# Expert weights held in thirty buffers, row loads in pairs, two accumulators in place of three

## The chip, the cores and the metric

The kernel runs on one core of one Trainium2 chip. The metric is the time of one execution on the device, in microseconds, as the median of several runs. A hardware profile of one execution stands beside it.

## The reference

A layer of a transformer in fp32 over x of 8 sequences with 256 tokens of 256 values (2048 tokens):

```python
# attention: 16 heads of 16 for q, one head for k and v, rotary positions with a scale, causal
x = x + attention(layernorm(x))            # w_q 256x256, w_kv 32x256, w_proj 256x256, bias
# mixture of experts: 64 experts, top 8 of each token
h = layernorm(x)                           # 2048 x 256
probs = softmax(h @ router_weight.T)       # 2048 x 64
top_v, top_i = top_k(probs, 8)             # not normalised again
for e in range(64):
    gate, up = split(h @ gate_up_proj[e].T)          # 128 and 128
    y = (silu(gate) * up) @ down_proj[e].T           # 256
    out += comb[:, e, None] * y                      # comb: top_v where e was chosen, else 0
x = x + out
```

So every token goes to 8 of 64 experts, and an expert gets 256 tokens on average.

## The kernel before

**Two phases.** Phase 1 runs over the B = 8 sequences (batches). For each it computes attention in twelve steps (`U = 12`), and beside the twelve steps of batch i it runs `stage1` of batch i + 1 (projection and rotary positions) and `stage3` of batch i - 1 (output projection, second norm, router, top 8, and the slots of the rows). `run_phase1` writes this order out once for all engines; each engine fills in its own part of a step. `ahead` is for loads two batches ahead and `root` for the reciprocal root of the variance and for work that is tied to a step. Batches 0, 1, 6 and 7 are written out, and batches 2 to 5 are two turns of a loop (L244) whose semaphore values are computed in registers.

**Dispatch.** In step 11 of `stage3` POOL (GpSimd) issues 16 indirect DMAs per batch (L443): each writes 128 rows of `row_sb` (normalised token, token number, 64 router probabilities: 321 values, 1284 bytes) to the DRAM tensor `rows`, at the places given by `slot_ix`. Each expert has a region of its own there, with 256 rows of padding ahead, which SP clears during phase 1 (L364).

**Experts.** Phase 2 (`run_phase2`) goes over the 64 experts, each with the last 256 rows of its region (two tiles of 128). Experts with more rows have overflow tiles of 128 rows each, 25 in this run, which come after the 64 (`extra`); what they are stands in `table`. For expert n every engine does `load(n)`, `up(n - 1)` and `down(n - 2)`:

- SP loads the rows into `xt[:, j]` (L393) and the weights, 384 KB, into `w_sb[:, j]` (L397, L309), with j = n mod 8 (`NB = 8` buffers). The row load waits until the adds of the expert eight back have landed (`added[j]`), the weight load until its down projection is done. The weights of the first eight experts are loaded after phase 1 (L368). A partition gets row p and row 128 + p, two pieces of 1284 bytes (`rows_of`). For overflow tiles ACT issues six of eight weight loads, four tiles ahead (L581), and SP two.
- TensorE transposes the rows (L948), multiplies by gate and up weights (L957) and by the down weights (L968). ACT applies silu (L586), DVE multiplies (L792) and scales by the router's probability into `y` (L798, ACT L593).
- POOL adds the 128 rows of each tile of `y` to an accumulator in DRAM with an accumulating indirect DMA (L462), at the token numbers in the rows.

**Accumulators.** Adds to one accumulator must not be in flight together if they may name the same token. So there are three: `out` itself, which holds the attention's result, and `acc1` and `acc2`, which SP clears at the start (L337). `ACC_OF` gives the accumulator of each buffer and `LAST_ADD` how many experts back the last add to the same one was: 5, 3, 3, 3, 3, 3, 2, 2 for buffers 0 to 7. POOL waits for that add to have landed (L459), then issues its own two. Adds to different accumulators overlap.

**End.** When all adds have landed, POOL adds `acc1` and then `acc2` to `out` with accumulating DMAs of 1 MB, a half of the tokens at a time. The add of `acc2` to a half waits for that of `acc1` (L472 to L481).

**Order.** Each engine goes through its own instructions in order and waits on semaphores. SP's DMAs share one queue (q1), POOL's are on q0, ACT's on q10; all run on the same 16 DMA engines. `keep_warm` (L813) gives TensorE matmuls without use while it waits.

Of the kernel before, what the change touches and what calls it, by code (L numbers as in the profile page):

```python
# [8 lines left out]
F32 = mybir.dt.float32  # L9
# [52 lines left out]

def moe_block(nc, x, wqkv, wproj, bproj, wrouter, wexpert, cos_t, sin_t, consts, out, rows, acc1, acc2):
    acc = (out, acc1, acc2)
    with ExitStack() as ctx:
# [77 lines left out]

        w_sb = sb("w_sb", [P, NB, WCOLS])
        xt = sb("xt", [P, NB, NT, ROW])
# [3 lines left out]
        hid = sb("hid", [P, 2, SLOTS])  # L149
        y = sb("y", [P, NB, NT, D])  # L150

# [59 lines left out]
        def run_phase1(eng, score=nothing, turn=nothing, weigh=nothing, stage3=nothing, stage1=nothing,  # L211
# [45 lines left out]
        def run_phase2(eng, load=nothing, up=nothing, down=nothing):  # L257
# [3 lines left out]

            def main(m, q, j):

                if not isinstance(m, int) or m < E:
                    load(m, q, j, NT, m, None, n_over)
                if not isinstance(m, int) or 1 <= m <= E:
                    up(m - 1, q if j >= 1 else q - 1, (j - 1) % NB, NT)
                if not isinstance(m, int) or 2 <= m:
                    down(m - 2, q if j >= 2 else q - 1, (j - 2) % NB, NT)
# [36 lines left out]


        def load_weights(eng, e, j):
            eng.dma_start(w_sb[:, j, :], wexpert[bass.ds(e * P, P), :]).then_inc(w_loaded[j], 16)  # L309

        @block.sync
        def _(sp):
# [44 lines left out]
            def root(i, h, par, s):  # L357
                if s == 5 and h is not None:

                    wait(sp, x2_ready, i - 1)  # L360
                    sp.dma_start(xb[:, par, :, :], rows_of(x, i * S, NT)).then_inc(ld_xb[par], 16)
                if 0 <= s < E // B and h is not None:

                    sp.dma_start(rows_of(rows, (i * (E // B) + s) * REGION, NT), zeros[:]).then_inc(zero_stored, 16)  # L364

            run_phase1(sp, stage3=stage3, ahead=ahead, root=root)

            for e in range(NB):  # L368
                load_weights(sp, e, e)
            sp.wait_ge(table_ready, 1)  # L370

            def load(n, q, j, nsub, e, extra_no, n_over):

                own_weights = not (isinstance(n, int) and n < NB)
                if e is None:
                    own_weights = j in SP_LOADS or isinstance(n, int) and n < E + AHEAD
                if e is None and own_weights:
                    e = sp.value_load(table[0:1, bass.ds(extra_no + OV_E, 1)], min_val=0, max_val=E - 1)
# [6 lines left out]
                if isinstance(n, int) and n == 0:  # L385

                    for p in range(2):
                        for t in range(NT):
                            sp.wait_ge(sent[p][t], B // 2 * TOPK * 16)
                    sp.wait_ge(zero_stored, (2 * ((T + PAD) // PAD) + 1 + E) * 16)  # L390
# [12 lines left out]
        def _(pool):  # L403
# [45 lines left out]
            for par in range(2):  # L449
                pool.wait_ge(x2_stored[par], B // 2 * 16 + 16)  # L450
            pool.wait_ge(zero_stored, (2 * ((T + PAD) // PAD) + 1 + E) * 16)
# [31 lines left out]

        @block.scalar
        def _(act):
# [81 lines left out]
            def load(n, q, j, nsub, e, extra_no, n_over):  # L567
# [7 lines left out]
                if extra_no is not None and ahead_j not in SP_LOADS:  # L575
                    with act.If(n_over > extra_no + AHEAD):
# [3 lines left out]
                        wait(act, down_ready, n + (AHEAD - NB + 1))  # L580
                        load_weights(act, e, ahead_j)  # L581

# [221 lines left out]
        def _(pe):  # L804
# [146 lines left out]
            def up(n, q, j, nsub):  # L951
                pe.wait_ge(w_loaded[j], q * 16 + 16)
                pe.wait_ge(xtT_ready, n + 1)
                wait(pe, hid_ready, n - 1)
                for gu in range(2):
                    for c in range(2):
                        last = mm(psG[j % 2][:, gu * SLOTS:gu * SLOTS + nsub * P],  # L957
                                  w_sb[:, j, c * 2 * F + gu * F:c * 2 * F + (gu + 1) * F],
                                  xtT[:, j % 2, c, 0:nsub * P], start=(c == 0), stop=(c == 1))
                last.then_inc(gu_ready, 1)  # L960

            def down(n, q, j, nsub):
                pe.wait_ge(hid_ready, n + 1)

                wait(pe, y_dve, n - 1)
                wait(pe, y_act, n - 1 if nsub == NT else E)
                for a in range(nsub):
                    last = mm(psY[a][j % 2][:, 0:D], hid[:, j % 2, a * P:(a + 1) * P],  # L968
                              w_sb[:, j, 4 * F:4 * F + D], start=True, stop=True)
                last.then_inc(down_ready, 1)  # L970
# [62 lines left out]
```

## Time and profile before

| | us |
|---|---|
| median of 3 runs | 720.16 (718.87 to 720.78) |
| span of the profiled execution | 717.5 |
| TensorE busy | 585.2 (82%) |
| POOL busy | 395.0 (55%) |
| VectorE, ScalarE busy | 285.4, 285.8 (40% each) |
| DMA engines | 100% busy or near it from about 380 us to 670 us |
| HBM traffic | 70.08 MB read, 73.40 MB written |

All that follows on the kernel before rests on that one profiled execution. Its times count from the first instruction. Busy times of an engine are added up over the whole span and so mix attention, where one engine can be the limit, with the expert stage, where another is; each stage has to be read by itself. TensorE's granted clock is full for most of the span and drops to half in short stretches.

### The profile page before, as it was taken

Reading aid. Unit: us, or ns where it says so; the run is one execution under the profiler, and the core shown is the slowest. Engines: PE = TensorE matmul, PEld = TensorE weight load, DVE = VectorE, ACT = ScalarE, POOL = GpSimd, SP = SyncE. Lnnn points to the kernel's source line nnn. Section 1 sums busy time; section 2 is a strip of 40 time slices with the busy share of each in tenths; the row PEclk is TensorE's granted clock in tenths of the full one; section 3 lists DMA queues with packets and bytes.
Section 4 is the critical chain, followed back from the end, with each engine's and each line's share of the span. In section 5 each row is a group of like instructions: output and inputs, shape, how many; then the busy total and the mean of one; then the engine's idle time right before and its main releaser. Section 6 shows DMA issues by size and latency. Waiting matters only on the chain.

```text
span 717.5 us, 13017 instructions
## 1 busy us (share of the span) xinstructions
PE 585.2 (82%) x3245; PEld 443.8 (62%) x3245; DVE 285.4 (40%) x910; ACT 285.8 (40%) x711; POOL 395.0 (55%) x336
## 2 busy tenths in 40 slices
PE   6899999999999999895279897879788798676800
PEld 3577776767676766673158776757666586455600
DVE  3365656565747565644103222232232233132400
ACT  2564747464655645432014343334333243122200
POOL 1110172736364542626627787787878878765630
PEclk9999999999999987987589999999999999899965
DMA  9911446363727270603767999999999999999867
GB/s 296 335 28 54 138 154 187 140 200 110 227 101 222 93 232 37 214 30 139 271 193 139 245 264 237 278 242 265 241 259 262 241 279 240 245 264 231 199 100 162
DMA packets 93368, 139.77 MB, mean 195 GB/s; under 512 B 9489, under 2 KB 77329, under 8 KB 92817
## 3 DMA queue, kind: packets, MB, share of 16 engines
q1 hardware_dynamic: 62416, 88.12, 39.1%
q0 software_dynamic: 28752, 45.30, 31.0%
q10 hardware_dynamic: 2160, 5.90, 2.3%
q8 instruction: 16, 0.26, 0.2%
q14 instruction: 24, 0.19, 0.1%
HBM read 70.08 MB, written 73.40 MB: 200 GB/s over the span
## 4 chain that ended last, share of the span: by engine, by line
PE 36%; DMA 23%; issue 14%; POOL 10%; DVE 9%; DVEq 3%; ACT 2%; SPq 1%; POOLq 1%; ACTq 0%
DMA acc<-y,xt 9%; PE psS L834 8%; PE psO L862 7%; DMA xt<-rows 7%; POOL acc L462 5%; DMA out_dram<-y,xt 5%; PE psT L848 4%; PE psS L957 3%; PE psC L903 2%; DVE neg_max L615 2%; POOL rows L443 2%; POOL out_dram L462 2%; DMA out_dram<-acc 2%; PE psC L821 1%; PE psS L813 1%
## 5 line engine op out<-in xcount | busy, mean ns | idle before, releaser
L462 POOL DMA_INDIRECT acc<-y,xt x114 | 177.3, 1555 | 58.2 <-issue 28.6
L443 POOL DMA_INDIRECT rows<-row_sb,slot_ix x128 | 123.5, 965 | 116.3 <-DVE slot_ix L742 69.2
L957 PE MATMUL psS<-xtT,w_sb 128*128 128x256 f32 (+1 forms) x712 | 156.9, 366 | 0.7 <-issue 0.3
L497 ACT ACTIVATE probs<-psS,neg_max 128x128 f32<-128x128 f32 (+1 forms) x256 | 90.4, 421 | 115.3 <-DVE neg_max L615 112.4
L957 PEld LDWEIGHTS psS<-xtT,w_sb 128*128 128x128 f32 x712 | 123.2, 202 | 14.8 <-issue 3.1
L834 PE MATMUL psS<-kbd,qT 128*128 128x512 f32 x192 | 105.7, 633 | 2.2 <-ACT kbd L539 2.2
L792 DVE TENSOR_TENSOR hid<-gate,psS 128x256 f32<-128x256 f32 (+1 forms) x89 | 34.1, 383 | 181.9 <-ACT gate L586 177.9
L615 DVE TENSOR_REDUCE neg_max<-psS 128x2 f32<-128x512 f32 (+1 forms) x96 | 66.3, 691 | 76.2 <-PE psS L837 75.4
L862 PEld LDWEIGHTS psO<-v,pT 128*128 128x128 f32 x768 | 94.9, 195 | 1.2 <-issue 0.5
L862 PE MATMUL psO<-v,pT 128*128 128x17 f32 x768 | 95.2, 257 | 0.2 <-DVE attn L634 0.2
L848 PEld LDWEIGHTS psT<-consts_sb,probs 128*128 128x128 f32 x384 | 45.9, 144 | 49.3 <-ACT probs L497 26.2
L462 POOL DMA_INDIRECT out_dram<-y,xt x39 | 60.7, 1557 | 27.7 <-DVE y L798 15.3
L586 ACT ACTIVATE gate<-psS 128x256 f32<-128x256 f32 (+1 forms) x89 | 31.5, 354 | 103.8 <-PE psS L957 92.3
L848 PE MATMUL psT<-consts_sb,probs 128*128 128x128 f32 x384 | 60.4, 281 | 7.6 <-ACT probs L497 7.5
L423 POOL TENSOR_TENSOR qk<-rot_a,rot_b 128x272 f32<-128x272 f32 x16 | 12.2, 764 | 92.8 <-DVE rot_b L693 92.7
L968 PE MATMUL psT<-w_sb,hid 128*128 128x256 f32 x178 | 55.6, 395 | 0.6 <-DVE hid L792 0.5
L571 ACT COPY xtT<-psA 128x512 f32<-128x512 f32 (+1 forms) x45 | 23.6, 524 | 63.9 <-PE psA L948 63.5
L948 PE MATMUL psB<-consts_sb,xt 128*128 128x128 f32 x152 | 26.8, 294 | 26.9 <-DMA xt<-rows 26.8
L948 PE MATMUL psA<-consts_sb,xt 128*128 128x128 f32 x154 | 26.3, 287 | 27.3 <-DMA xt<-rows 27.2
L798 DVE TENSOR_SCALAR y<-psT,pcol 128x256 f32<-128x256 f32 x89 | 43.0, 483 | 3.6 <-PE psT L968 1.2
L948 PEld LDWEIGHTS psA<-consts_sb,xt 128*128 128x128 f32 x154 | 17.1, 142 | 41.5 <-DMA xt<-rows 28.5
L948 PEld LDWEIGHTS psB<-consts_sb,xt 128*128 128x128 f32 x152 | 17.4, 145 | 40.5 <-DMA xt<-rows 32.3
(133 smaller groups left out, 677.4 us busy)
## 6 DMA issues: line engine op xcount, KB each, us to landing
w_sb<-wexpert SPq DMA_DIRECT2D x74, 384.0 KB, 5.3
rows<-zeros SPq DMA_DIRECT2D x64, 321.0 KB
xt<-rows SPq DMA_DIRECT2D x64, 321.0 KB, 4.4
w_sb<-wexpert ACTq DMA_DIRECT2D x15, 384.0 KB, 5.3
acc<-zeros SPq DMA_DIRECT2D x18, 256.0 KB
out_dram<-acc POOLq DMA_DIRECT2D x4, 1024.0 KB, 9.5
xt<-rows SPq DMA_DIRECT2D x25, 160.5 KB, 4.2
x_sb<-x SPq DMA_DIRECT2D x8, 256.0 KB, 3.3
```

The costliest lines, as they stand in the source:

```text
L443: nc.gpsimd.indirect_dma_start(rows, bass.IndirectOffsetOnAxis(ap=slot_ix[:, par, t, k:k + 1], axis=0), row_sb[:, par, t, :], None).then_i ...
L462: nc.gpsimd.indirect_dma_start(acc[ACC_OF[j]], bass.IndirectOffsetOnAxis(ap=xt[:, j, a, ID:ID + 1].bitcast(U32), axis=0), y[:, j, a, :], N ...
L497: last = nc.scalar.activation(probs[:, u % 2, k * nk:(k + 1) * nk], psS[u % 2][:, k * nk:(k + 1) * nk], ACT.Exp, bias=neg_max[:, u % 2, k: ...
L615: v.reduce_max(neg_max[:, u % 2, 0:nh], psS[u % 2][:].rearrange("p (h k) -> p h k", h=nh), AX.X, negate=True).then_inc(max_ready, 1)
L792: v.tensor_tensor(hid[:, j % 2, 0:nsub * P], gate[:, j % 2, 0:nsub * P], psG[j % 2][:, SLOTS:SLOTS + nsub * P], ALU.mult).then_inc(hid_rea ...
L798: v.tensor_scalar(y[:, j, 0, :], psY[0][j % 2][:, 0:D], pcol[:, j, 0:1], None, ALU.mult).then_inc(y_dve, 1)
L834: mm(psS[u % 2][:].rearrange("p (h k) -> p h k", h=nh), qT[:, par, h0 // G, t * P:(t + 1) * P], kbd[:, par, g0:g0 + nh, 0:nk], start=True, ...
L848: last = tp(psT[u % 2][:, k * P:(k + 1) * P], probs[:, u % 2, k * P:(k + 1) * P], ident)
L862: last = mm(psO[:, (h0 + k) * VW:(h0 + k + 1) * VW], pT[:, u % 2, block_no * P:(block_no + 1) * P], v1[:, par, kt, :], start=(kt == 0), st ...
L948: last = tp(psX[j % 2][:, c * S + a * P:c * S + (a + 1) * P], xt[:, j, a, c * P:(c + 1) * P], ident)
L957: last = mm(psG[j % 2][:, gu * SLOTS:gu * SLOTS + nsub * P], w_sb[:, j, c * 2 * F + gu * F:c * 2 * F + (gu + 1) * F], xtT[:, j % 2, c, 0:n ...
L968: last = mm(psY[a][j % 2][:, 0:D], hid[:, j % 2, a * P:(a + 1) * P], w_sb[:, j, 4 * F:4 * F + D], start=True, stop=True)
```

## The change

- The weight buffer has `NW = 30` places in place of 8. Experts 0 to 29 are loaded during phase 1, five per batch in batches 0 to 5, in steps 7 to 11 (`root` of SP). Expert n - 8 + 30 is loaded when SP comes to expert n, for n from 8 to 41. The eight loads after phase 1 go. Overflow tiles use places 4 to 11 (`XW = 4`) as they used the eight before.
- `xt` is loaded by `in_pairs`: partition p gets rows 2p and 2p + 1, one piece of 2568 bytes. The expert's arithmetic is by rows, and each row brings its token number, so their order is free.
- Two accumulators, `out` and `acc1`, taken in turn: each add waits for the one two experts back (`back = NACC`). `acc2` is neither cleared nor added at the end, where one accumulating DMA per half is left.
- `y` has no buffer of its own and uses that of `kbd`, which only phase 1 needs.
- Both loops whose trip count is fixed are written out: batches 2 to 5 of phase 1, and experts 8 to 63 of phase 2. The loop over overflow tiles stays.

```diff
@@ constants
-ACC_OF = (0, 1, 2, 0, 1, 2, 1, 2)
-LAST_ADD = [next(k for k in range(1, NB + 1) if ACC_OF[(j - k) % NB] == a) for j, a in enumerate(ACC_OF)]
+NW = 30
+XW = 4
+XW_USES = sum(e % NW == XW for e in range(E))
+NACC = 2
+W_PER_BATCH = 5
@@ buffers
-        w_sb = sb("w_sb", [P, NB, WCOLS])
+        w_sb = sb("w_sb", [P, NW, WCOLS])
...
-        y = sb("y", [P, NB, NT, D])
+        y = kbd[:].rearrange("p b g n -> p (b g n)").rearrange("p (j t n) -> p j t n", j=NB, t=NT)
...
-        w_loaded = [sem(f"w_loaded{j}") for j in range(NB)]
+        w_loaded = [sem(f"w_loaded{j}") for j in range(NW)]
@@ run_phase1
-            with eng.Fori(1, (B - 2) // 2) as it:
-                batch((it * 2, it, 0))
-                batch((it * 2 + 1, it, 1))
+            for i in range(2, B - 2):
+                batch((i, i // 2, i % 2))
@@ run_phase2
-            for m in range(NB):
-                main(m, 0, m)
-            with eng.Fori(1, E // NB) as q:
-                for j in range(NB):
-                    main(q * NB + j, q, j)
-            for m in range(E, E + 2):
-                main(m, m // NB, m % NB)
+            for m in range(E + 2):
+                if m < E:
+                    load(m, m // NB, m % NB, NT, m, None, n_over)
+                if 1 <= m <= E:
+                    up(m - 1, (m - 1) // NB, (m - 1) % NB, NT)
+                if 2 <= m:
+                    down(m - 2, (m - 2) // NB, (m - 2) % NB, NT)
@@ helpers
+        def weights_of(n, q, j, nsub):
+
+            if nsub == NT:
+                return n % NW, (n // NW + 1) * 16
+            return XW + j, (q - E // NB) * 16 + (XW_USES + 1) * 16
...
+        def in_pairs(dram, r0, n):
+            return dram[bass.ds(r0, n * P), :].rearrange("(p a) n -> p a n", p=P)
@@ SP
-                for k in (1, 2):
+                for k in range(1, NACC):
                     sp.dma_start(rows_of(acc[k], a * PAD, NT), zeros[:, :, 0:D]).then_inc(zero_stored, 16)
...
+                if s >= U - W_PER_BATCH and h is not None:
+                    e = i * W_PER_BATCH + s - (U - W_PER_BATCH)
+                    if e < NW:
+                        load_weights(sp, e, e)
 
             run_phase1(sp, stage3=stage3, ahead=ahead, root=root)
 
-            for e in range(NB):
-                load_weights(sp, e, e)
             sp.wait_ge(table_ready, 1)
...
-                sp.dma_start(xt[:, j, 0:nsub, :], rows_of(rows, r0, nsub)).then_inc(x_loaded[j], 16)
+                sp.dma_start(xt[:, j, 0:nsub, :], in_pairs(rows, r0, nsub)).then_inc(x_loaded[j], 16)
                 if own_weights:
 
                     wait(sp, down_ready, n - (NB - 1))
-                    load_weights(sp, e, j)
+                    load_weights(sp, e, XW + j)
+                if nsub == NT and n >= NB and n - NB + NW < E:
+
+                    wait(sp, down_ready, n - (NB - 1))
+                    load_weights(sp, n - NB + NW, (n - NB + NW) % NW)
@@ POOL
-                back = LAST_ADD[j]
+                back = NACC
...
-                        acc[ACC_OF[j]], bass.IndirectOffsetOnAxis(ap=xt[:, j, a, ID:ID + 1].bitcast(U32), axis=0),
+                        acc[j % NACC], bass.IndirectOffsetOnAxis(ap=xt[:, j, a, ID:ID + 1].bitcast(U32), axis=0),
...
-            for a in (1, 2):
-                for half in range(2):
-                    tokens = slice(half * T // 2, (half + 1) * T // 2)
-                    if a == 2:
-
-                        pool.wait_ge(summed[half], 16)
-                    pool.dma_start(out[tokens, :], acc[a][tokens, :], accum_op=ALU.add,
-                                   max_dma_last_dim=8192).then_inc(summed[half], 16)
             for half in range(2):
-                pool.wait_ge(summed[half], 2 * 16)
+                tokens = slice(half * T // 2, (half + 1) * T // 2)
+                pool.dma_start(out[tokens, :], acc1[tokens, :], accum_op=ALU.add,
+                               max_dma_last_dim=8192).then_inc(summed[half], 16)
+            for half in range(2):
+                pool.wait_ge(summed[half], 16)
```

ACT's weight loads for overflow tiles go to `XW + ahead_j`, and TensorE takes the place of the weights and the count to wait for from `weights_of`.

## Rows read from the trace of the kernel before

**Rows 1.** Busy time by stage: start:end, length, engines, PEclk, DMA share, GB/s
```profile
core 0: us, PE busy (x) PEld busy (x) DVE busy (x) ACT busy (x) POOL busy (x), PEclk, DMA share, GB/s
57.00:94.00 37.00, 35.77 (x229) 26.93 (x229) 22.93 (x75) 22.10 (x61) 7.69 (x9) 1.00 0.36 107
378.00:625.00 247.00, 207.87 (x1032) 169.79 (x1030) 68.65 (x197) 91.18 (x194) 199.11 (x128) 0.98 1.03 248
625.00:672.00 47.00, 35.15 (x204) 26.72 (x204) 15.20 (x51) 11.05 (x34) 28.28 (x19) 0.93 0.96 247
```

**Rows 2.** POOL in order of time: start, length, instruction, idle time before it
```profile
377.95 1.61 POOL L462 DMA_INDIRECT out_dram<-y,xt  x1 [14.70 <-DVE y L798]
...
392.90 1.56 POOL L462 DMA_INDIRECT acc<-y,xt  x1 [0.30 <-issue]
...
401.21 1.55 POOL L462 DMA_INDIRECT acc<-y,xt  x1 [1.17 <-DMA acc<-y,xt]
...
578.00 1.56 POOL L462 DMA_INDIRECT acc<-y,xt  x1 [0.30 <-issue]
...
586.21 1.55 POOL L462 DMA_INDIRECT acc<-y,xt  x1 [1.07 <-DMA acc<-y,xt]
...
625.12 1.55 POOL L462 DMA_INDIRECT out_dram<-y,xt  x1 [0.30 <-issue]
...
671.68 1.55 POOL L462 DMA_INDIRECT acc<-y,xt  x1 [1.33 <-DVE y L798]
...
685.58 1.55 POOL L462 DMA_INDIRECT out_dram<-y,xt  x1 [0.30 <-issue]
```

**Rows 3.** The chain that ended last, around 460 us: start, length, what
```profile
456.82 5.82 DMA acc<-y,xt
462.68 0.75 issue
```

**Rows 4.** Line 462, scatter issue to landing: 400 to 610, 624 to 671, 671 to 690
```profile
DMA to landing us min/median/max: 4.1/5.6/7.5
...
DMA to landing us min/median/max: 3.8/5.8/7.1
...
DMA to landing us min/median/max: 3.7/3.8/3.9
```

**Rows 5.** Waits of 0 to 57 us, the only ones for a DMA (second as long)
```profile
PEld psS L813 <- DMA consts_sb<-consts: 5.3, 1, 5.3
```

**Rows 6.** SP's issues in order of time: clears of accumulators, weights after phase 1
```profile
5.45 13.97 SPq L337 DMA_DIRECT2D acc<-zeros  x18
...
339.30 4.77 SPq L309 DMA_DIRECT2D w_sb<-wexpert  x8
```

**Rows 7.** DMA queues, 400 to 610 us: packets, MB, share of 16 engines
```profile
DMA packets 38232, 53.61 MB, mean 255 GB/s; under 512 B 3493, under 2 KB 31195, under 8 KB 38229
...
q1 hardware_dynamic: 22601, 39.35, 58.3%
```

**Rows 8.** TensorE in order of time: first projection matmul (L878) during batches 0, 1, 5
```profile
56.85 0.73 PE L878 MATMUL psB<-wqkv_sb,xnT 128*128 128x288 f32 x2
...
93.54 0.97 PE L878 MATMUL psB<-wqkv_sb,xnT 128*128 128x288 f32 x3
...
242.58 0.73 PE L878 MATMUL psB<-wqkv_sb,xnT 128*128 128x288 f32 x2
```

**Rows 9.** POOL in order of time: second of the last 16 row scatters
```profile
344.57 0.96 POOL L443 DMA_INDIRECT rows<-row_sb,slot_ix  x1 [1.88 <-issue]
345.84 0.96 POOL L443 DMA_INDIRECT rows<-row_sb,slot_ix  x1 [0.30 <-issue]
```

**Rows 10.** The end of the chain: first round of adding the accumulators
```profile
691.85 12.49 DMA out_dram<-acc
```

**Rows 11.** Line 478, adding the accumulators: duration, first and last start; landing
```profile
L478 POOL DMA_DIRECT2D out_dram<-acc x4: 814/859/1190, 691.3 to 704.6; - x4
...
DMA to landing us min/median/max: 8.2/9.5/12.5
```

More of the change, by code:

```diff
@@ L60, in wait, with moe_block @@
     eng.wait_ge(sem, value)
-def moe_block(nc, x, wqkv, wproj, bproj, wrouter, wexpert, cos_t, sin_t, consts, out, rows, acc1, acc2):
-    acc = (out, acc1, acc2)
+def moe_block(nc, x, wqkv, wproj, bproj, wrouter, wexpert, cos_t, sin_t, consts, out, rows, acc1):
+    acc = (out, acc1)
     with ExitStack() as ctx:
@@ L260, in run_phase2 @@
             n_over = eng.value_load(table[0:1, N_OVER:N_OVER + 1], min_val=0, max_val=OVER)
[L262 to L269, printed above, removed]
-            for m in range(NB):
-                main(m, 0, m)
-            with eng.Fori(1, E // NB) as q:
-                for j in range(NB):
-                    main(q * NB + j, q, j)
-            for m in range(E, E + 2):
-                main(m, m // NB, m % NB)
+            for m in range(E + 2):
[5 more added lines that the diff above has]
+                    down(m - 2, (m - 2) // NB, (m - 2) % NB, NT)
             def extra(m, q, j):
@@ L364, in root @@
                     sp.dma_start(rows_of(rows, (i * (E // B) + s) * REGION, NT), zeros[:]).then_inc(zero_stored, 16)
+                if s >= U - W_PER_BATCH and h is not None:
+                    e = i * W_PER_BATCH + s - (U - W_PER_BATCH)
+                    if e < NW:
+                        load_weights(sp, e, e)
             run_phase1(sp, stage3=stage3, ahead=ahead, root=root)
-            for e in range(NB):
-                load_weights(sp, e, e)
             sp.wait_ge(table_ready, 1)
             def load(n, q, j, nsub, e, extra_no, n_over):
[L374 to L377, printed above, removed]
+                own_weights = e is None and (j in SP_LOADS or isinstance(n, int) and n < E + AHEAD)
+                if own_weights:
                     e = sp.value_load(table[0:1, bass.ds(extra_no + OV_E, 1)], min_val=0, max_val=E - 1)
@@ L389, in load @@
                             sp.wait_ge(sent[p][t], B // 2 * TOPK * 16)
-                    sp.wait_ge(zero_stored, (2 * ((T + PAD) // PAD) + 1 + E) * 16)
+                    sp.wait_ge(zero_stored, (NACC - 1) * ((T + PAD) // PAD) * 16 + (1 + E) * 16)
                 wait(sp, added[j], adds_before(q, j, nsub))
-                sp.dma_start(xt[:, j, 0:nsub, :], rows_of(rows, r0, nsub)).then_inc(x_loaded[j], 16)
+                sp.dma_start(xt[:, j, 0:nsub, :], in_pairs(rows, r0, nsub)).then_inc(x_loaded[j], 16)
                 if own_weights:
                     wait(sp, down_ready, n - (NB - 1))
-                    load_weights(sp, e, j)
+                    load_weights(sp, e, XW + j)
+                if nsub == NT and n >= NB and n - NB + NW < E:
+                    wait(sp, down_ready, n - (NB - 1))
+                    load_weights(sp, n - NB + NW, (n - NB + NW) % NW)
             run_phase2(sp, load=load)
@@ L450, in _ @@
                 pool.wait_ge(x2_stored[par], B // 2 * 16 + 16)
-            pool.wait_ge(zero_stored, (2 * ((T + PAD) // PAD) + 1 + E) * 16)
+            pool.wait_ge(zero_stored, (NACC - 1) * ((T + PAD) // PAD) * 16 + (1 + E) * 16)
             def down(n, q, j, nsub):
@@ L580, in load @@
                         wait(act, down_ready, n + (AHEAD - NB + 1))
-                        load_weights(act, e, ahead_j)
+                        load_weights(act, e, XW + ahead_j)
             def up(n, q, j, nsub):
@@ L951, in up @@
             def up(n, q, j, nsub):
-                pe.wait_ge(w_loaded[j], q * 16 + 16)
+                w, w_count = weights_of(n, q, j, nsub)
+                pe.wait_ge(w_loaded[w], w_count)
                 pe.wait_ge(xtT_ready, n + 1)
@@ L957, in up @@
                         last = mm(psG[j % 2][:, gu * SLOTS:gu * SLOTS + nsub * P],
-                                  w_sb[:, j, c * 2 * F + gu * F:c * 2 * F + (gu + 1) * F],
+                                  w_sb[:, w, c * 2 * F + gu * F:c * 2 * F + (gu + 1) * F],
                                   xtT[:, j % 2, c, 0:nsub * P], start=(c == 0), stop=(c == 1))
@@ L966, in down @@
                 wait(pe, y_act, n - 1 if nsub == NT else E)
+                w, _ = weights_of(n, q, j, nsub)
                 for a in range(nsub):
                     last = mm(psY[a][j % 2][:, 0:D], hid[:, j % 2, a * P:(a + 1) * P],
-                              w_sb[:, j, 4 * F:4 * F + D], start=True, stop=True)
+                              w_sb[:, w, 4 * F:4 * F + D], start=True, stop=True)
                 last.then_inc(down_ready, 1)
@@ L1028 @@
     rows = nc.dram_tensor("rows", (E * REGION, ROW), F32, kind="Internal").ap()
-    acc = [nc.dram_tensor(f"acc{i}", (T + PAD, D), F32, kind="Internal").ap() for i in (1, 2)]
-    moe_block(nc, *args, out, rows, *acc)
+    acc1 = nc.dram_tensor("acc1", (T + PAD, D), F32, kind="Internal").ap()
+    moe_block(nc, *args, out, rows, acc1)
     r = run(nc, [arrays], core_ids=[0])
```

## The prediction

> **What bounds the kernel now.** I read the windows by stage first [rows 1]: attention (until about 341 us) keeps TensorE busy 35.8 of 37 us per batch with the DMA engines at 0.36, so TensorE is the bound there and DMA has room. The expert stage (378 to 625) has the DMA share at 1.03 and POOL at 199 of 247 us; the 25 overflow tiles (625 to 687) stay at 0.96. Then I read the order in time of POOL [rows 2]: a scatter-add takes 1.55 us and 0.30 us follows, 1.86 us each, two per expert, so POOL alone sets a floor of 3.72 us per expert, 64 x 3.72 = 238.1 us. The 64 experts take 625.12 - 377.95 = 247.2 us, 3.86 each. So POOL bounds that stage, with 9 us lost. The reader should see where: with the three accumulators six of the eight buffers find the last add to theirs three or more experts back; buffers 6 and 7 find it two back. From the first scatter of buffer 4 to that of buffer 6 two experts pass, 7.44 us at the floor. The seven such pairs from 392.90 to 586.21 measure 8.31, 7.44, 8.48, 8.83, 8.37, 7.98, 8.21: mean 8.23 us, 4.11 per expert [rows 2]. The chain of waits says what is in one [rows 3]: second scatter's start to landing, 5.8 us, then 0.80 us until the next scatter starts. A pair is 1.86 + landing + 0.80, so 8.23 means a landing of 5.57, and the view of line 462 has 5.6 as the median [rows 4]. That is the trace of before measuring the new rule in advance: with two accumulators every add waits for the one two back. It decides once a landing exceeds 7.44 - 2.66 = 4.78 us. A scatter with nothing beside it lands in 3.8 (671 to 690) [rows 4].
>
> **The change part by part**, against the profiled execution's 717.5 us.
>
> *Accumulator clearing.* Nine of 18 stores go; SP spent 13.97 us on them, 7.0 is saved [rows 6]. In the first 57 us the only DMA that anything waits for is that of the constants, ahead of them [rows 5]: 0.
>
> *Weights in attention.* SP issues five loads of 0.393 MB per batch in batches 0 to 5, steps 7 to 11, at 4.77 / 8 = 0.6 us each [rows 6]. Queued behind them on SP and its ring are the x load two batches ahead, clears of row regions, and the store of x2 of the next batch, which SP reaches only tens of us later. In the expert stage 39.35 MB of q1 took 0.583 x 210 = 122 us of the 16 engines [rows 7], so 1.97 MB take 6.1 us, share 0.36 to 0.53 [rows 1]. The cover is that room: 0, up to +2 if a burst holds a POOL row scatter or x.
>
> *Phase 1 without its loop.* Register arithmetic and back edges go from four batches. From one batch's first projection matmul to the next: 36.69 us for the straight-line batch 1, then 149.04 / 4 = 37.26 in the loop [rows 8]. At most 4 x 0.57 = 2.3; as the loop batches also differ among themselves I take half, -1.1 (0 to -2.3). The Trainium skill ("Runtime: NRT & Kernel Launch", Instruction fetch mechanics) says that a taken branch out of the fetched window stalls an engine, which speaks for the full 2.3; the sum would then be 1.2 lower.
>
> *End of attention.* Eight weight loads (339.3 to 344.1) go from beside the last 16 row scatters. POOL idles 1.88 us before the second of those, 0.30 before the others [rows 6, 9]. If the loads are the cause 1.6 is won, if not 0: -0.8. First row loads: fewer, larger packets, -0.3 (-0.8 to +0.3).
>
> *Main stage.* Weights of experts 0 to 29 are there. Loads for 30 to 63 are issued at experts 8 to 41, one each as before. So until expert 41 the DMA work per expert is unchanged but for row packets of 2568 instead of 1284 bytes; from 42 on 0.393 MB of about 0.98 MB per expert is missing (53.61 MB in 210 us, 210 / 3.86 = 54.4 experts [rows 7]). Experts 0 to 3 go at 3.72, their adds landing almost alone. For about 38 experts (4 to 41) the two-back rule sets the pace: 4.11 if landings stay at 5.57, 3.72 if they fall to 4.78. Stretching 3.86 to 4.1 lowers the DMA share of 1.03 by some 6%, the larger packets a bit more, so I estimate a landing of 5.34, 4.00 per expert. It lies near the measured end since the load is. For the last 22 I take 3.74: the row load alone fits between two scatters. Sum 38 x 4.00 + 26 x 3.74 = 249.2, +2.0. Ends: 238.1 (-9.1) and 38 x 4.11 + 26 x 3.72 = 252.9 (+5.7).
>
> *Overflow tiles.* Each still loads its own weights and has one scatter. 18 intervals (625.12 to 671.68) took 46.56 us, 2.59 each; six more until 685.58 took 13.9 [rows 2]. Now an add waits for the one two back: (landing + 0.80) / 2. With the 5.8 of this stretch [rows 4] that is 3.30. But each tile holds the engines 2.59 x 0.96 = 2.49 us, so at 3 us the share would be 0.83; the landing then lies between 3.8 and 5.8, nearer the upper, 5.1 by estimate: 2.95 x 18 = 53.1, +6.5. The last six have landings of 3.8, (3.8 + 0.8) / 2 = 2.3 as before: 0. Ends 0 and 18 x 0.71 = +12.8.
>
> *Final sum.* Two accumulating copies of 1 MB instead of four in two rounds. The first round ends at 691.85 + 12.49 = 704.34; the second is issued at 704.62 and lands some 9.5 later, 714.1; the program then needs 3.4 us to its end at 717.5 [rows 10, 11]. Without round two the end is 704.34 + 3.4 = 707.7 (-9.8), a little earlier as nothing runs beside the second half: -10.1 (-9.5 to -11).
>
> *Sum:* -1.1 - 0.8 - 0.3 + 2.0 + 6.5 - 10.1 = -3.8, so 713.7 us of span. The median of the runs is 2.66 above the span of before (720.16 against 717.5); added, 716.4.
>
> **The rivals.** *Landings do not fall (slower).* The two-back wait takes the place of the DMA relief. For it: the seven pairs are this very wait, at this load. Against: 8.23 and 5.8 were measured with the share at 1.03 and 0.96, and the wait itself thins the load. It decides from a pair of starts above about 8.1 us in the main stage or 6 in the overflow. Price: +5.7 and +12.8 for the two stages: 717.5 - 12.3 + 18.5 = 723.7, as a run 726.4. *POOL alone.* Landings fall below 4.78 everywhere in the main stage and to 4.5 in the overflow (2.65 each, +1.1): 717.5 - 12.3 - 9.1 + 1.1 = 697.2, run 699.9. For it: 3.8 alone, and rows in half as many packets. Against: weight loads still run beside two thirds of the experts. A middle case, each half way between this and the forecast, is 708. *The change does not relieve DMA.* Landings stay at 5.57 also without weights beside them: 60 experts at 4.11 (+14.3), overflow +12.8: 732.3, run 735.0. Against it: what is left per expert is about 0.6 of the bytes. *Larger packets hold the scatters longer.* A packet of q1, rows and weights mixed, takes 0.583 x 16 x 210 / 22601 = 87 ns for 1741 bytes, so a row packet about 64, and doubled 64 more [rows 7]. Eight scatter packets per engine, each behind one row packet, land 0.51 later, 0.26 per expert over 38: +9.7, 726.1. The Trainium skill ("DMA: Bandwidth & Descriptors", Queues, rings and completion order) has each engine alternate between the queues packet by packet; by that rule this rival comes true. No row here shows a scatter beside 2568-byte packets.
>
> **How the numbers follow.** The forecast has 0.45, with its own range 711 to 721. The middle case 0.12, POOL alone 0.08, landings that do not fall 0.22, larger packets 0.05, no relief 0.05, and 0.03 for an attention stage that loses by bursts or by another granted clock. A measurement tells 0.3% from no change, 718.0 to 722.3. Faster: 0.30 of the forecast's 0.45, 0.12, 0.08, together 0.50. Same: 0.12 of the forecast's and 0.05 of the others' lower parts, 0.17. Slower: the rest, 0.33. The range leaves out POOL alone and no relief with the outer edges: 703 to 730.
>
> **What the profile would show.** Two accumulating copies at the end and 10 us between their issue and the last landing's wait gone: right on the largest gain. POOL's starts four scatters apart: 8.0 us until expert 41 and 7.44 to 7.5 after it; if the first is 8.2 or more the relief failed, if 7.44 the two-back wait never decided. Overflow scatters 2.9 to 3.0 apart, with "DMA acc" as what POOL waits for, where now it is partly VectorE's y. Projection matmuls 36.7 apart in batches 2 to 5, no engine of attention waiting for a DMA. The idle time before the second of the last 16 row scatters: 0.30 or 1.9. The prediction is wrong if landings near 5 never appear, if main-stage starts follow a row load rather than an add, or if the granted clock in attention (two drops below full between 242 and 341) moves.

## The result and the profile after

The changed kernel takes 744.03 us (median of 4 runs, 741.96 to 746.30) against 719.51 for the kernel before: ratio 1.0328, 95% interval 1.0287 to 1.0369. It is slower by 3.3%, outside the range of 703 to 730. The profiled execution has a span of 740.1 us, 22.6 more than the 717.5 of before. Some executions of every kernel run over 1.5% above its fastest at a lower granted clock; every ratio leaves them out, the medians of the experiments take them in, and where the profiled execution was one of them (e5b, e7, e9) no stages are given.

POOL in order of time, changed kernel (start, length, instruction, idle time before it); its scatter-add is line 468, and the rows answer to [rows 2, 9]:

```profile
342.88 0.97 POOL L449 DMA_INDIRECT rows<-row_sb,slot_ix  x1 [1.88 <-issue]
...
377.76 1.62 POOL L468 DMA_INDIRECT out_dram<-kbd,xt  x1 [16.20 <-DVE kbd L800]
...
390.96 1.55 POOL L468 DMA_INDIRECT acc<-kbd,xt  x1 [2.21 <-DMA acc<-kbd,xt]
...
394.69 1.55 POOL L468 DMA_INDIRECT out_dram<-kbd,xt  x1 [0.31 <-issue]
...
533.15 1.55 POOL L468 DMA_INDIRECT acc<-kbd,xt  x1 [1.80 <-DMA acc<-kbd,xt]
...
536.88 1.55 POOL L468 DMA_INDIRECT out_dram<-kbd,xt  x1 [0.30 <-issue]
...
648.05 1.55 POOL L468 DMA_INDIRECT out_dram<-kbd,xt  x1 [0.30 <-DMA acc<-kbd,xt]
...
704.07 1.55 POOL L468 DMA_INDIRECT out_dram<-kbd,xt  x1 [1.29 <-DVE kbd L800]
...
718.82 1.55 POOL L468 DMA_INDIRECT out_dram<-kbd,xt  x1 [1.59 <-issue]
724.25 1.77 POOL L480 DMA_DIRECT2D out_dram<-acc  x2 [3.87 <-issue]
```

The span divides at the first scatter, the first overflow scatter, the last scatter and the start of the final adding:

| stretch | before | after | difference | forecast |
|---|---|---|---|---|
| to the first scatter | 378.0 | 377.8 | -0.2 | -2.2 |
| 64 experts | 247.2 | 270.3 | +23.1 | +2.0 |
| overflow, first scatter to last | 60.5 | 70.8 | +10.3 | +6.5 |
| last scatter to final adding | 5.7 | 5.4 | -0.3 | 0 |
| final adding to the end | 26.2 | 15.9 | -10.4 | -10.1 |

So the loss lies in the 64 experts (what the overflow loses the final adding gives back), and there mostly in one part. The first four take 394.69 - 377.76 = 16.9 us (14.95 before); the 32 experts from 4 to 36 take 536.88 - 394.69 = 142.2, 4.44 each, against 3.88 before, +18.2; the last 28 take 111.2 against 108.2.

Busy time by stage, changed kernel (columns as in [rows 1]):

```profile
57.00:94.00 37.00, 35.57 (x228) 26.94 (x229) 22.62 (x73) 21.79 (x58) 8.58 (x10) 1.00 0.52 164
94.00:131.00 37.00, 34.74 (x224) 26.32 (x225) 23.32 (x73) 21.79 (x58) 18.95 (x22) 1.00 0.70 218
378.00:540.00 162.00, 129.37 (x621) 105.51 (x620) 42.22 (x117) 55.33 (x117) 115.06 (x74) 0.96 0.93 213
540.00:626.00 86.00, 71.85 (x360) 58.90 (x358) 23.89 (x67) 31.91 (x67) 69.00 (x45) 1.00 0.87 155
648.00:705.00 57.00, 39.35 (x223) 31.29 (x223) 16.10 (x54) 12.02 (x37) 29.00 (x19) 0.89 0.86 208
```

While weights are still loaded, the DMA share is 0.93 (1.03 before) and POOL is busy 71% of the time (81% before): neither the DMA engines nor POOL are as full as they were, a latency sets the pace. Landings tell which. Those of `acc1` and of `out`, 390 to 536 us, then both together for 540 to 628 and for 648 to 704 (they answer to [rows 4]):

```profile
DMA to landing us min/median/max: 4.5/6.0/7.4
...
DMA to landing us min/median/max: 3.7/4.5/5.7
...
DMA to landing us min/median/max: 3.7/4.2/6.1
...
DMA to landing us min/median/max: 3.8/5.1/7.1
```

The two accumulators get the same adds from the same code, yet `acc1` lands in 6.0 and `out` in 4.5. The waits of 400 to 540 us say the same (us in total, times, longest):

```profile
POOL acc L468 <- DMA acc<-kbd,xt: 22.4, 11, 3.0
```

POOL waits for the adds to `acc1` and hardly ever for those to `out`. Every pair of experts is then 1.86 + 6.16 + 0.87 = 8.89 us long, where 6.16 is the mean landing of the second add of an expert, the one that is waited for, and 0.87 the time from that landing to the next scatter: the 16 pairs from 390.96 to 533.15 measure 8.89 in the mean, where the seven two-back pairs before had 8.23 [rows 2]. One period, first SP in order of time, then POOL's four scatters and the chain of waits:

```profile
496.64 0.33 SPq L395 DMA_DIRECT2D xt<-rows  x1
497.01 0.43 SPq L308 DMA_DIRECT2D w_sb<-wexpert  x1
498.19 0.33 SPq L395 DMA_DIRECT2D xt<-rows  x1
498.56 0.43 SPq L308 DMA_DIRECT2D w_sb<-wexpert  x1
505.32 0.33 SPq L395 DMA_DIRECT2D xt<-rows  x1
505.70 0.43 SPq L308 DMA_DIRECT2D w_sb<-wexpert  x1
```

```profile
497.34 1.55 POOL L468 DMA_INDIRECT acc<-kbd,xt  x1 [2.07 <-DMA acc<-kbd,xt]
499.20 1.57 POOL L468 DMA_INDIRECT acc<-kbd,xt  x1 [0.30 <-issue]
501.07 1.56 POOL L468 DMA_INDIRECT out_dram<-kbd,xt  x1 [0.31 <-issue]
502.93 1.57 POOL L468 DMA_INDIRECT out_dram<-kbd,xt  x1 [0.30 <-issue]
```

```profile
489.94 6.53 DMA acc<-kbd,xt
...
496.61 0.73 issue
...
499.20 5.96 DMA acc<-kbd,xt
```

The second add to `acc1` lands at 496.48, the second one to `out`, issued 3.75 us after it, already at 497.82, 1.3 us later: the two experts' scatters follow each other without a gap, and the later pair lands faster. Each landing frees a row buffer, so SP issues rows and weights of two experts, 1.44 MB, between 496.64 and 498.99, and then nothing for 6.3 us. The next scatters to `acc1` are issued into this burst. Scatters alone move no packet in their first 2.0 us and 144 packets in the 1.5 after that (before, 377.95 to 379.95 and 379.95 to 381.45). The scatter of 497.34 should so start at 499.4; from 499.4 to 500.6 the queues read

```profile
q1 hardware_dynamic: 126, 0.31, 93.0%
...
q0 software_dynamic: 2, 0.00, 1.1%
```

From 500.9 to 502.4 both queues move side by side:

```profile
q1 hardware_dynamic: 124, 0.32, 62.7%
q0 software_dynamic: 110, 0.11, 47.8%
```

When the burst is through, the pair to `out` has the engines nearly to itself (share of q0 82.8% from 503 to 505) and lands early, beside the late one to `acc1`. So the pattern renews itself. This is one period; that the burst matters in all of them is for the experiments to show.

### The profile page after: what moved, and what is told of

Its sections match the earlier page's. It is cut to its first block, busy times and chain, and to the rows that moved or that the text cites. A ratio compares the mean times of both kernels' runs of the same rounds, so it can differ in the third digit from the quotient of the medians.

```text
span 740.1 us, 12039 instructions
## 1 busy us (share of the span) xinstructions
PE 586.9 (79%) x3228; PEld 448.4 (61%) x3245; DVE 287.6 (39%) x910; ACT 285.6 (39%) x711; POOL 394.1 (53%) x334
## 4 chain that ended last, share of the span: by engine, by line
PE 32%; DMA 27%; issue 13%; POOL 11%; DVE 10%; DVEq 2%; ACT 2%; POOLq 1%; another core or an unknown queue 1%; SPq 0%; ACTq 0%
DMA acc<-kbd,xt 13%; DMA out_dram<-kbd,xt 9%; PE psS L836 7%; PE psO L864 7%; POOL acc L468 5%; POOL out_dram L468 4%; PE psT L850 4%; DMA xt<-rows 3%; PE psS L960 2%; DVE neg_max L617 2%; PE psC L905 2%; POOL rows L449 2%; PE psC L823 1%; PE psC L917 1%; PE psB L880 1%
## 5 line engine op out<-in xcount | busy, mean ns | idle before, releaser
L960 PE MATMUL psS<-xtT,w_sb 128*128 128x256 f32 (+1 forms) x712 | 159.2, 370 | 0.4 <-issue 0.2
L468 POOL DMA_INDIRECT out_dram<-kbd,xt x77 | 120.2, 1561 | 62.4 <-DVE kbd L800 21.3
L468 POOL DMA_INDIRECT acc<-kbd,xt x76 | 118.7, 1561 | 57.5 <-DMA acc<-kbd,xt 29.4
L850 PE MATMUL psT<-consts_sb,probs 128*128 128x128 f32 x384 | 60.5, 281 | 8.9 <-ACT probs L499 8.3
L972 PE MATMUL psT<-w_sb,hid 128*128 128x256 f32 x178 | 57.6, 407 | 0.9 <-DVE hid L794 0.8
L788 DVE COPY pcol<-xt 128x2 f32<-128x2 f32 (+1 forms) x89 | 17.6, 197 | 79.8 <-DMA xt<-rows 68.0
L573 ACT COPY xtT<-psB 128x512 f32<-128x512 f32 (+1 forms) x44 | 23.2, 528 | 60.1 <-PE psB L950 59.9
```

The lines of the kernel that those rows point to most:

```text
L468: nc.gpsimd.indirect_dma_start(acc[j % NACC], bass.IndirectOffsetOnAxis(ap=xt[:, j, a, ID:ID + 1].bitcast(U32), axis=0), y[:, j, a, :], No ...
L573: nc.scalar.copy(xtT[:, j % 2, :, 0:nsub * P], psX[j % 2][:].rearrange("p (c n) -> p c n", c=2)[:, :, 0:nsub * P]).then_inc(xtT_ready, 1)
L850: last = tp(psT[u % 2][:, k * P:(k + 1) * P], probs[:, u % 2, k * P:(k + 1) * P], ident)
L960: last = mm(psG[j % 2][:, gu * SLOTS:gu * SLOTS + nsub * P], w_sb[:, w, c * 2 * F + gu * F:c * 2 * F + (gu + 1) * F], xtT[:, j % 2, c, 0:n ...
```

## The experiments

Twelve runs followed: eight further kernels, the changed one again (e5), and three of the eight a second time (e5b is e4, and e6b and e7b are e6 and e7). The stages are those of the table above, each from POOL's order of time in the kernel's profile; "middle" is us per expert from expert 4 to 36. Stages come from one profile of each. e1 to e4 ran in one job, e5, e5b, e6 and e7 in a second, e6b, e7b, e8 and e9 in a third, each on a chip of its own; the kernels of a job share the runs of the kernel before (medians 720.57, 720.92, 719.84). "Before" and "changed" are the runs of the result.

| kernel | runs, us | ratio to before (95%) | first scatter | experts | middle | overflow | final |
|---|---|---|---|---|---|---|---|
| before | 719.51 | | 378.0 | 247.2 | 3.88 | 60.5 | 26.2 |
| changed | 744.03 | 1.0328 (1.0287-1.0369) | 377.8 | 270.3 | 4.44 | 70.8 | 15.9 |
| e1 before, two accumulators | 747.98 | 1.0407 (1.0308-1.0505) | 373.6 | 276.4 | 4.37 | 72.5 | 15.8 |
| e2 before, row pairs | 723.46 | 1.0040 (0.9994-1.0086) | 377.8 | 251.6 | 3.91 | 61.3 | 26.7 |
| e3 changed, three accumulators | 717.12 | 0.9971 (0.9926-1.0016) | 372.2 | 251.5 | 3.95 | 60.1 | 26.4 |
| e4 changed, no row pairs | 736.43 | 1.0251 (1.0157-1.0344) | 372.9 | 268.4 | 4.42 | 70.9 | 16.4 |
| e5 changed, again | 740.94 | 1.0287 (1.0228-1.0346) | 374.5 | 272.0 | 4.47 | 73.4 | 16.0 |
| e5b changed, no row pairs, again | 737.49 | 1.0245 (1.0183-1.0306) | | | | | |
| e6 three accumulators, no row pairs | 713.82 | 0.9934 (0.9900-0.9969) | 374.7 | 245.0 | 3.87 | 60.9 | 26.1 |
| e6b the same, again | 712.07 | 0.9917 (0.9876-0.9958) | 377.1 | 244.6 | 3.85 | 60.4 | 26.1 |
| e7 changed, later weights by ACT | 731.89 | 1.0184 (1.0131-1.0238) | | | | | |
| e7b the same, again | 733.29 | 1.0229 (1.0163-1.0294) | 370.9 | 264.7 | 4.27 | 71.7 | 16.2 |
| e8 changed, no later weights | 717.21 | 0.9995 (0.9952-1.0039) | 369.0 | 251.4 | 3.89 | 69.4 | 16.0 |
| e9 before, straight-line | 719.43 | 1.0008 (0.9967-1.0049) | | | | | |

**Which part of the change.** The first four take one part alone or undo one.

e1, the two accumulators alone:

```diff
-ACC_OF = (0, 1, 2, 0, 1, 2, 1, 2)
+ACC_OF = (0, 1, 0, 1, 0, 1, 0, 1)
```

(with one accumulator cleared and one final round). Expected:

> The kernel before with two accumulators taken in turn, nothing else changed (eight weight buffers, loops, rows at 1284 bytes; one final adding round). Theory A, the two-back wait under full DMA load makes the loss: main stage 265 to 272 us in place of 247, overflow about 70 in place of 60, final adding 10 less, so 739 to 746 in all, as the changed kernel. Theory B, the larger row packets hold the scatters: this kernel does not have them, so its landings stay at 5.6, main stage 4.11 per expert (262), in all 725 to 732.

Measured 747.98 and a main stage of 276.4, both a little above what theory A had. The two accumulators alone cost as much as the whole change or more: the intervals of the ratios overlap, the main stage is 6 us longer. The row pairs are not in this kernel, yet its landings show the same split, `acc1` and `out`, 389 to 525 us:

```profile
DMA to landing us min/median/max: 4.2/5.7/7.4
...
DMA to landing us min/median/max: 3.7/4.4/5.2
```

and of the two accumulators POOL waits for `acc1` (for `out` 0.3 us in all):

```profile
POOL acc L462 <- DMA acc<-y,xt: 19.1, 11, 3.0
```

Its middle, 4.37, is close to the changed kernel's 4.44. Its last 28 experts take 650.0 - 529.6 = 120.4 us (4.30 each) where the changed kernel, without weight loads there, takes 111.2: the moved weights save 9 us of what the accumulators cost.

e2 and e4, the row pairs:

```diff
-                sp.dma_start(xt[:, j, 0:nsub, :], rows_of(rows, r0, nsub)).then_inc(x_loaded[j], 16)
+                sp.dma_start(xt[:, j, 0:nsub, :], in_pairs(rows, r0, nsub)).then_inc(x_loaded[j], 16)
```

for e2 in the kernel before, and the reverse in the changed one for e4. Expected of e2:

> The kernel before with row loads in pairs (2568 bytes) and nothing else. Theory B: landings of the scatters in the main stage rise from 5.6 to about 6.1, and the two buffers of eight that wait two back cost 0.5 us more per round of eight: +4 us, 724. Theory A: landings unchanged or lower, 718 to 720.

Expected of e4:

> The changed kernel with rows loaded as before (two pieces of 1284 bytes per partition). Theory B: scatter landings fall by 0.5 us, the middle of the main stage from 4.44 to about 4.2 per expert, 8 to 10 us less than the changed kernel: 734 to 736. Theory A: 742 to 748, no gain or a little loss.

The main stage of e2 rose by 4.4 us, the +4 of theory B, but the landings of line 465 from 400 to 610 us rose only from 5.6 to 5.8 in the median, not to 6.1. The total of e4 fell nearly as far as theory B had it, its main stage did not: 268.4 against 270.3, middle 4.42 and not 4.2. Of the 6.1 us between the two profiled executions 4.9 lie ahead of the first scatter, where pairs play no part. So both ran again side by side. Expected:

> The changed kernel once more, beside the next ones on one chip. All theories: 740 to 746. It is the base for the three others.

> The changed kernel with rows in two pieces of 1284 bytes, once more. If the larger packets hold the scatters (theory B): 6 to 9 us under the changed kernel of this job, with its first scatter at the same time. If the 7 us between the two in earlier jobs were chip and clock: within 3 us of it.

Pairs cost 740.94 - 737.49 = 3.5 us there, between what the two theories had (3.0 by the ratios), 2.9 in e2 (723.46 against 720.57), and 3.3 between e3 and e6, in different jobs. No comparison is clear of noise by itself. All have one sign, and so have the main stages: 251.6 against 247.2, 270.3 against 268.4, 251.5 against 245.0. The pairs gain nothing and seem to lose about 3 us; how is not shown.

e3, three accumulators again, with all else changed:

```diff
-                back = NACC
+                back = LAST_ADD[j]
```

(with `ACC_OF`, `acc2` and both final rounds as before.)

> The changed kernel with three accumulators in the old order (two final rounds, all three cleared): thirty buffers, pairs and straight-line code stay. Theory A: the main stage returns to 247 or less (the last third, without weight loads, at 3.72 per expert gives 3 to 5 us), overflow 60, final adding 10 more: 714 to 719. Theory B: main stage stays above 250, 722 to 728.

717.12: the loss is gone, at the price of the final round (26.4 against 15.9). Against the kernel before the total is no change clear of noise. Main stage 251.5, 4 us over what theory A had and in the range of theory B; that is about the price of the pairs.

**Why two accumulators cost so much: the load or the burst.** In e7 the later weights are issued by ACT, behind its copy of the transposed rows:

```diff
@@ SP, load
-                if nsub == NT and n >= NB and n - NB + NW < E:
-
-                    wait(sp, down_ready, n - (NB - 1))
-                    load_weights(sp, n - NB + NW, (n - NB + NW) % NW)
@@ ACT, load, after the copy to xtT
+                if nsub == NT and n >= NB and n - NB + NW < E:
+                    wait(act, down_ready, n - (NB - 1))
+                    load_weights(act, n - NB + NW, (n - NB + NW) % NW)
```

> The changed kernel with the weight loads of experts 30 to 63 issued by ACT after its copy of the transposed rows, some 4 us later than SP did. Bytes, waits and accumulators stay. Theory C, the two landings come together, release the rows and weights of two experts in one burst and the next scatters queue behind that burst: the landings of the held accumulator fall from 6.0 to 5.3, the middle of the main stage from 4.44 to 4.1 per expert, 11 us less than the changed kernel. Theory D, only the amount of DMA work counts: the middle stays at 4.4, within 3 us.

731.89 against 740.94 in the same job: 9 us less for the same bytes, the same waits and the same accumulators. (The intervals of the two ratios just overlap, 1.0238 and 1.0228.) The edit moves two things, the time of the loads and their queue, from SP's q1 to ACT's q10. Once more, for a profile:

> The changed kernel with later weights issued by ACT, once more for a profile of an undisturbed execution. Theory C (the burst): both accumulators land alike, near 5.4, middle of the main stage 4.15 to 4.3 per expert, against 4.45, about 732. Theory D (amount of work alone): middle 4.4 and above, 738 or more.

Landings of `acc1` and `out`, 389 to 525 us, in e7b, and POOL's waits of 390 to 525:

```profile
DMA to landing us min/median/max: 4.2/5.5/6.9
...
DMA to landing us min/median/max: 4.1/5.4/6.4
```

```profile
POOL out_dram L464 <- DMA out_dram<-kbd,xt: 6.6, 5, 1.7
POOL acc L464 <- DMA acc<-kbd,xt: 6.4, 4, 2.4
```

It came out as theory C had it, total and middle. The split is gone, POOL waits for both accumulators alike and 13 us in place of 22, and the middle falls from 4.47 (e5) to 4.27. The issues of the weight loads of experts 30 to 63 show what the edit did to the bursts: their distances alternate between 6.9 and 1.9 us in the mean in the changed kernel (6.7 and 2.0 in e1, for the loads issued at the same experts), and are 4.3 and 4.2 in e7b, as they were 4.0 and 3.8 in the kernel before. A load now follows its row load by 5.5 us and not by 0.4. So the burst is a cause of its own; what part of its price the other queue may have given back no run separates. Of the 12.3 us between the profiled executions of e5 and e7b, 7.3 lie in the 64 experts and 3.6 ahead of the first scatter, where the edit plays no part. It is not all: 4.27 is above the 4.11 of a steady two-back pair.

e8 takes the load away. It loads no weights for experts 30 to 63, which use those of experts 0 to 29, so the result of these experts is another one:

```diff
-                if nsub == NT and n >= NB and n - NB + NW < E:
-
-                    wait(sp, down_ready, n - (NB - 1))
-                    load_weights(sp, n - NB + NW, (n - NB + NW) % NW)
```

> The changed kernel without any weight load for experts 30 to 63: they compute with the weights of experts 0 to 29, so the output is not that of the reference. Two accumulators, two-back waits and row loads stay. If landings follow the DMA work beside them, the middle of the main stage falls to what its last third has now, 3.8 to 3.9 per expert: main stage 246 to 250 in place of 271, in all 717 to 721. If the two-back wait itself, or two streams of adds, cost it, the middle stays above 4.2.

Middle 3.89 and total as expected, the 64 experts with 251.4 a little above the 246 to 250; the landings of `acc1`, those of `out`, and the stages 378 to 530 and 540 to 600 us:

```profile
DMA to landing us min/median/max: 3.7/4.2/5.7
...
DMA to landing us min/median/max: 3.7/4.2/5.8
```

```profile
378.00:530.00 152.00, 129.45 (x649) 107.36 (x648) 42.76 (x121) 57.52 (x121) 122.42 (x80) 0.99 0.88 153
540.00:600.00 60.00, 49.12 (x245) 39.98 (x244) 16.90 (x46) 21.57 (x46) 47.93 (x32) 1.00 0.88 155
```

The median of 4.2 mixes the two adds of an expert. The second one, which is waited for, has a median of 4.79 and a mean of 4.71, right at the turning point of 4.78: the two-back wait still decides about every other time, but by little, and two accumulators go nearly at POOL's pace (3.89 against 3.72). Of the changed kernel's 4.47 in the middle (e5), 0.20 go with the issue by ACT (e7b) and 0.38 more with the weight bytes themselves (e7b to e8), from one profile each. Its total, 717.21, holds a part that is not the edit's: see the last section.

**A version that beats both.** e6 keeps thirty buffers and straight-line code, and takes back the accumulators and the row pairs:

> Thirty weight buffers and straight-line code with three accumulators and rows in two pieces, so the kernel before plus the weights alone. Theory A, that landings decide only where the wait is two back, and POOL's floor of 3.72 per expert elsewhere: the relief of the last third is worth nothing, main stage 246 to 249, in all 714 to 720, no change clear of noise against before. If the relief did count: 708 to 712.

713.82 against 720.92 in its job, ratio 0.9934 (0.9900 to 0.9969), faster than before beyond the interval, by 0.7%. The total lies just under the range of theory A, the main stage of 245.0 too: that the relief is worth nothing was wrong. To tell the moved weights from the straight-line code, e9 writes out both fixed loops in the kernel before:

```diff
-            with eng.Fori(1, (B - 2) // 2) as it:
-                batch((it * 2, it, 0))
-                batch((it * 2 + 1, it, 1))
+            for i in range(2, B - 2):
+                batch((i, i // 2, i % 2))
...
-            with eng.Fori(1, E // NB) as q:
-                for j in range(NB):
-                    main(q * NB + j, q, j)
-            for m in range(E, E + 2):
+            for m in range(NB, E + 2):
                 main(m, m // NB, m % NB)
```

> The kernel before with both fixed loops written out and nothing else. If the gain of the three-accumulator version with thirty weight buffers (7 us under before) is the straight-line code: 713 to 716, projection matmuls of batches 2 to 5 closer than 37.26. If it is the weights: 719 to 722, no change; the distance of the projection matmuls stays 37.2.

> Thirty weight buffers, straight-line code, three accumulators, rows in two pieces, once more beside the straight-line kernel: 712 to 716. If it stays 5 us or more under the straight-line kernel, the weights make the gain, in the stretch before the first scatter and in the main stage; if both are equal, the code does.

719.43 and 712.07, with 719.84 for the kernel before: the code is worth nothing that the interval of e9 (0.4% to either side) would show, the weights 7 us. The projection matmuls of e9 are 37.27 apart. The DMA queues of e6b from 530 to 600 us, then line 470's landings from 539 to 600, where the kernel before has q1 at 57.3% and 5.5:

```profile
q0 software_dynamic: 5379, 4.89, 56.6%
q1 hardware_dynamic: 5041, 6.13, 32.8%
```

```profile
DMA to landing us min/median/max: 3.8/4.3/6.6
```

POOL's waits for adds to `acc1` and `acc2` between 400 and 605 us fall from 7.7 to 3.3 us. The profiled executions, 713.5 and 717.5, differ by 4.0, of which 2.6 in the 64 experts and 0.9 ahead of them. Where the other 3 us of the medians come from no profile here shows.

## Why the prediction was wrong, point by point

**What bounds the kernel** held. POOL's 1.86 us per scatter is unchanged, 4.78 us as the turning point is borne out by e8 and by the last third (read on the second add of each expert), and two accumulators do cost what the two-back wait costs.

**The step that failed** is the middle of the main stage: "I estimate a landing of 5.34, 4.00 per expert". Measured were 6.0 for the accumulator that is waited for, 8.89 per pair, 4.44 per expert. On 32 experts this is 14 us. No rival reached 744.03 either; the highest had 735.0. The seven pairs of before gave a landing of 5.57 in a stream whose loads were more evenly spread (4.0 and 3.8 us apart), six of eight experts being free of the wait, and I let it fall with a DMA share that falls. It was wrong to take it over: when every expert waits two back, the scatters go in fours, their landings come together, and since a landing is also what releases the loads, the loads go in bursts (6.9 and 1.9 us apart) into which the next scatters are issued. The DMA share did fall as argued, from 1.03 to 0.93, and the landing that counts rose. The step left out that landing -> load is a loop with the wait, so its phase had to be followed as well as its load.

**The rival "landings do not fall"** named the right sign and place, at 726.4 with a chance of 0.22. It kept 5.57 and 4.11 where 6.16 and 4.44 came. From its point of decision, pairs above 8.1 us, it was right.

**First four experts.** Forecast 3.72 each, as their adds land almost alone; they take 16.9 us in place of 14.9. The second add of the second expert, issued at 383.45, landed after 6.64 us, and POOL waited for it.

**Last third.** Forecast 3.74 per expert; the last 28 take 3.97 against 3.86 before. The landing over all, 4.2, is under 4.78 in the median, but it mixes the two adds of an expert: the first lands in 3.9, the second, which is waited for, in 4.7 in the median and 4.84 in the mean. 13 of those 28 are above 4.78, and each such excess is lost, as POOL has no slack to give back.

**Granted clock.** The prediction named a moved clock in attention as a sign of being wrong. Its mean from 242 to 341 us was 0.87 before and is 0.86, and the first scatter moved by 0.2 us: the loss does not come from there.

**Overflow.** Forecast 2.95 per tile with a landing of 5.1; the landing is 5.1 and the 18 intervals take 56.0 us, 3.11 each (+9.5 for +6.5). The formula has no term for the times that POOL waits for VectorE's result between adds, 5.6 us in all from 648 to 704, beside 18.5 us for adds; how much of the 2.9 us over it they make is not worked out. The last six took 14.8 against 13.9. (The DMA share of 0.96 that the prediction gives for 625 to 687 is that of 625 to 672; to 687 it is 0.89.)

**Final adding.** -10.4 for -10.1: right.

**Loops of attention.** Forecast -1.1, measured 0: the first projection matmuls of batches 1 and 5 start at 92.41 and 241.36 in the changed kernel, 37.24 apart per batch against 37.26 [rows 8], and e9, with both loops written out, shows 37.27 and a ratio of 1.0008. The 36.69 of batch 1 is that batch's own (36.62 after). TensorE in order of time, after:

```profile
92.41 1.22 PE L880 MATMUL psB<-wqkv_sb,xnT 128*128 128x288 f32 x4
...
241.36 1.22 PE L880 MATMUL psB<-wqkv_sb,xnT 128*128 128x288 f32 x4
```

The Trainium skill ("Runtime: NRT & Kernel Launch", Instruction fetch mechanics) has a taken branch stall its engine when the target is outside what is already fetched, and the prediction took that to speak for the full 2.3; the trace shows no such time here, and whether these branches are of that kind it does not tell.

**Weights in attention** cost nothing, as argued: from 57 to 94 us the DMA share is 0.52 where 0.53 was worked out, from 94 to 131 it is 0.70 (0.51 before), and from 57 to 242 no engine waits for a DMA.

**End of attention.** The idle time of 1.88 us before the second of the last row scatters is there with no load beside it, so the eight weight loads were not its cause, and -0.8 was 0. Its cause was not tried.

**Larger packets.** A rival with 0.05, priced at +9.7. The runs show about +3, with one sign in three comparisons. The prediction has this rival come true if each engine alternates between the queues packet by packet, and there it took one packet for one row. The Trainium skill ("DMA: Bandwidth & Descriptors", Queues, rings and completion order) has a whole packet drained from one queue before the engine switches, and such a packet typically holds 9 to 17 descriptors. The profile counts finer: a scatter of 128 rows is 144 of its packets, 9 on each of 16 engines. So the rule does not say that doubled rows hold the scatters twice as long, and the 126 packets of q1 beside 2 of q0 in 1.2 us, 8 on each engine, do not speak against it. That scatter, issued 2.06 us earlier, would have been moving if alone; whether its descriptors were late or the engines kept to one queue, the trace does not tell.

## What to carry to other kernels

Before a buffer or an accumulator is taken out of a rotation, work out the wait as a pair (issue, landing, restart) and ask what else the same landing releases; if it releases the transfers that slow the landing, the load will come in bursts and an average latency does not hold. Read landings per accumulator or per buffer, and of the transfer that is waited for, not over all: 5.2 over all hid 6.0 beside 4.5, and 4.2 in the last third hid 4.7. A merge at the end that costs 10 us once can be cheaper than a wait in every step. Loads moved into a stage with room (30 of 64 weight loads, 22 of them out of the expert stage) gained 7 us with three accumulators; with two they gained about 9 in the last 28 experts, which did not make up for the wait.

## What was not expected of the hardware

- **Equal DMAs differ by a third when they fall at different points of a cycle**: 6.0 and 4.5 us, with DMA busy 93%; 34 loads issued some 5 us later, and on another queue, make it 5.5 and 5.4, with 9 us less in the median.
- **The start of the expert stage moves with the granted clock, by up to 9 us, between kernels whose work up to there is alike**: first scatter at 369.0 (e8), 370.9 (e7b), 377.8 (changed). TensorE's mean granted clock between 242 and 341 us was 0.91, 0.92 and 0.86. Busy time by stage, e8 and then the changed kernel:

```profile
242.00:341.00 99.00, 80.28 (x492) 57.83 (x491) 54.15 (x194) 40.26 (x106) 52.83 (x56) 0.91 0.41 137
...
242.00:341.00 99.00, 85.75 (x480) 62.82 (x482) 52.17 (x179) 39.67 (x104) 47.74 (x51) 0.86 0.39 128
```

From 57 to 242 us TensorE had been busy 95% of the time at the full 2.4 GHz (granted clock 1.00), and the stretches at 1.2 GHz after that fall at different places: from 242 to 280 us the mean was 0.82 in the kernel before and 0.96 in the changed one, from 280 to 315 it was 0.95 and 0.80. Over all 14 profiled executions, those with a mean of 0.90 to 0.92 from 242 to 341 us have their first scatter at 369.0 to 374.7, those with 0.86 to 0.88 at 377.1 to 381.6. A total of one execution can so be 5 to 9 us off through what happens before the expert stage, which is why the stages were compared.
